# Rows' store, spare rows and slot table between attention and experts: order and form changed

## The chip, the cores and the metric

The kernel runs on one core of a Trainium2 chip. The metric is the time of one execution on the device in microseconds; lower is better.

## The reference

One transformer block in float32 on `x` (16 sequences x 112 tokens x 256), with a context of 16 x 375 x 192. Cut to what is computed:

```python
x = x + tanh(g_xattn) * xattn(layernorm(x), ctx)      # 16 heads of 16, softmax over 375 context rows, Wq Wk Wv Wo
x = x + tanh(g_ffn) * ffn(layernorm(x))
# ffn, on n = 1792 rows:
probs = softmax(xf @ router_w.T)                      # 8 experts
topv, topi = top_k(probs, 2); probs = probs * mask; probs = probs / (probs.sum(-1) + 1e-9)
g = einsum('nd,edf->nef', xf, gate_w) + gate_b        # 256 -> 512
u = einsum('nd,edf->nef', xf, up_w) + up_b
y = einsum('ne,ned->nd', probs, einsum('nef,efd->ned', silu(g) * u, down_w) + down_b)
```

## The kernel before, in words

**Two stages.** `attention` runs over the 16 sequences in a software pipeline, with the context, scores and sums of neighbouring sequences overlapped. It leaves the rows after the first residual in SBUF (`XW`, 112 partitions x 16 sequences x 258 floats; the last two of the 258 are free for two weights per row), the mean and variance of each row (`mv2`) and the router's products (`routed`). On SP's queue it stores these rows to DRAM as `acc_scr` in two pieces: 13 sequences in the pipeline step `NB * i + c == B` (L315), the last three in the step `B + 3` (L318). The experts later add to `acc_scr`, and the end of the kernel copies it to `out`.

**Between the stages** (start of `experts`). VectorE takes the two best experts of each row, writes their weights into `XW` (L1470, semaphore `e_tw`), and from counts and ranks that TensorE sums it works out each choice's place in a list of slots, sorted by expert and padded to whole tiles of 256 slots: 21 tiles (`NT`) of two halves (`TH`), 42 columns (`NH`) of 128. ScalarE meanwhile overwrites the rows in `XW` with the normalised ones, sequence by sequence (L1258, semaphore `s_xn`). SP stores `XW` to DRAM as `xn_scr` in four pieces of four sequences (L1185, semaphore `i_row`). Behind the 1792 rows, `xn_scr` has 256 spare rows, which unused slots point to; GpSimd fills a tile with zeros (L1221) and SP stores it there (L1179, semaphore `i_zero`). An unused slot's choice is multiplied by weights that a spare row holds, and its result is added to a spare row of `acc_scr`, which nobody reads.

**The slot table** says for each slot which row of `xn_scr` it reads. A place `pos` is split into a chunk (its column, `pos // 128`) and an offset (its partition). For each of the two choices `k` there are two factors per row: `chunks` (a one in the chunk's column, and that times the row's value) and `col` (112 x 16 x 128, a one at the offset). 16 matmuls for each choice (L1347) sum their products to the table, the second choice (`k = 1`) first, and VectorE adds the number of a spare row for empty slots (L1522, semaphore `e_slot`). VectorE's order is: `chunks` of the second choice (L1503, L1512), `col` of the second choice (L1517), `chunks` of the first choice (L1503, L1512). `col` of the first choice is made by ScalarE: 16 passes |offset - line| of 128 elements (L1263), then one pass relu(1 - that) over all 2048 (L1266).

**Start of the expert tiles.** GpSimd waits for three things: the four stores of the rows, the store of the zero rows, and the table:

```python
pool.wait_ge(i_row, 16 * (B // WG))
pool.wait_ge(i_zero, 16)
pool.wait_ge(e_slot, 1)
fetch(pool, 0)
```

`fetch` (L1050) gathers the 2 x 128 rows of a tile from `xn_scr` by two indirect DMAs. TensorE turns the tile (L1361), ScalarE and VectorE split it into a high and a low part of 16 bits each, and products with the split gate and up weights follow (L1384), then the down projection (L1399). The loop over tiles keeps TensorE busy to the end; GpSimd adds each tile's result to `acc_scr` by an indirect DMA (L1242).

**Weights.** Gate and up weights (512 KB each, `load`, L1016) come through a ring of three buffers (`raw`), down projections (512 KB each, `load_down`, L1019) go to their place. ScalarE and VectorE split them (L1025, L1030, L1037, L1044). The first ones are issued on SP's queue at the start of `experts`, together with the biases (`braw`, L1176; `dbB`, 1 MB, L1180). SP then stores the rows, issues the third down projection, waits for the first tile's gather (`l_x[0]`) and goes on with the other weights.

**Queues.** SP's instructions run in the order in which they are written in each block; a wait in front of a transfer holds all that come behind it. All of SP's transfers share one queue, GpSimd's gathers have another.

Of the kernel before, what the change touches and what calls it, by code (L numbers as in the profile page):

```python
# [6 lines left out]
F32 = mybir.dt.float32  # L7
# [4 lines left out]
ALU = mybir.AluOpType  # L12
# [15 lines left out]
def build(nc, x, ctx_768, mask, g_xattn, g_ffn, Wq, Wk, Wv, Wo, router_w, gate_w, gate_b, up_w, up_b,  # L28
# [27 lines left out]
    with ExitStack() as whole:  # L56
# [8 lines left out]
        s_acc = [sem(f"attention_stored{u}") for u in range(2)]  # L65
        ident = keep("ident", [128, 128], F32)
# [16 lines left out]
def attention(nc, v):  # L83
# [7 lines left out]
    acc_scr, s_acc = v["acc_scr"], v["s_acc"]  # L91
    CTX = 2 * CK

    with ExitStack() as stack:
# [152 lines left out]
        with nc.Block() as block:  # L247
            @block.sync
            def _(sp):
# [34 lines left out]
                def step(i, c):  # L284
# [28 lines left out]
                    if isinstance(i, int) and NB * i + c == B:  # L313
                        sp.wait_ge(v_x1, B - NB)
                        sp.dma_start(kept_rows[:, 0:B - NB, :], X[:, 0:B - NB, :]).then_inc(s_acc[0], 16)  # L315
# [639 lines left out]
def experts(nc, v):  # L955
# [19 lines left out]
    with ExitStack() as stack:  # L975
# [80 lines left out]
        with ExitStack() as inner:  # L1056
# [8 lines left out]
            zero_rows = tmp("zero_rows", [128, TH, ROWW], F32)  # L1065
# [22 lines left out]
            i_sm, i_row, i_zero = isem("small_in"), isem("rows_written"), isem("zeros_written")  # L1088
            q_c, q_k, q_z = isem("pool_fill"), isem("pool_constants"), isem("pool_zeros")
# [78 lines left out]
        with nc.Block() as block:  # L1168
            @block.sync
            def _(sp):  # L1170
                load(sp, 0)
                load(sp, 1)
                load_down(sp, 0)
                load(sp, 2)
                for j, t in enumerate((gate_b, up_b)):
                    sp.dma_start(braw[:, j, :], t.rearrange("e (f p) -> (e f) p", p=128)).then_inc(i_sm, 16)  # L1176
                load_down(sp, 1)
                sp.wait_ge(q_z, 1)
                sp.dma_start(xn_scr[B * N:B * N + TS, :].rearrange("(h p) w -> p h w", p=128), zero_rows[:]).then_inc(i_zero, 16)  # L1179
                sp.dma_start(dbB[:], down_b.unsqueeze(0).to_broadcast([128, E, DIM])).then_inc(i_db, 16)  # L1180
                rows = xn_scr[0:B * N, :].rearrange("(b i) w -> i b w", i=N)
                sp.wait_ge(e_tw, 2)
                for g in range(B // WG):
                    sp.wait_ge(s_xn, WG * (g + 1))
                    sp.dma_start(rows[:, WG * g:WG * (g + 1), :], XW[:, WG * g:WG * (g + 1), :]).then_inc(i_row, 16)  # L1185
                load_down(sp, 2)
# [7 lines left out]
            def _(pool):  # L1194
# [26 lines left out]
                pool.memset(zero_rows[:], 0.0).then_inc(q_z, 1)  # L1221
                pool.wait_ge(i_row, 16 * (B // WG))
                pool.wait_ge(i_zero, 16)
# [25 lines left out]
            def _(act):  # L1249
# [12 lines left out]
                for b in range(B):  # L1262
                    ins = act.activation(col[:, 0, b, :], line[:], ACT.Abs, bias=offset[:, 0, b:b + 1], scale=-1.0)  # L1263
                ins.then_inc(a_col, 1)
                act.wait_ge(a_col, 1)
                act.activation(col[:, 0].rearrange("i b l -> i (b l)"), col[:, 0].rearrange("i b l -> i (b l)"),  # L1266
# [370 lines left out]
```

## Time and profile before

| | us |
|---|---|
| median of 3 runs | 561.27 |
| lowest and highest | 557.2, 562.57 |
| the profiled execution | 561.69 |
| its span, first to last instruction | 559.9 |

| engine | busy us | share of the span |
|---|---|---|
| TensorE | 475.1 | 85% |
| VectorE | 407.3 | 73% |
| ScalarE | 324.5 | 58% |
| GpSimd | 297.7 | 53% |

The profile is of one execution; its times are microseconds from the start of the span. Busy shares are means over two stages and the stretch between them: TensorE is busy nearly throughout in the attention (to about 318) and in the expert tiles (from about 346), and hardly at all between. The change lies in that stretch.

### The profile page before, as it was taken

The numbers are of one execution on the slowest core, as the hardware profiler recorded it, in microseconds if no ns is written. First come the engines' busy times: TensorE is split into PE (matmuls) and PEld (weight loads), VectorE is DVE, ScalarE is ACT, GpSimd is POOL, SyncE is SP. The second block draws the span as 40 slices with busy tenths as digits, with TensorE's granted clock in tenths as the row PEclk, the third lists the DMA queues.
The fourth block names the chain that finished last, engine by engine and source line by source line (L and its number), as shares of the span: only waits on it lengthen the run. The fifth ranks groups of instructions, "written<-read, shape, count | busy, mean of one in ns | idle before, by whom it ended". The sixth has DMA issues, their size and how long they took to land. (4 is left out here: it accounts for less than half of the span.)

```text
span 559.9 us, 15117 instructions
## 1 busy us (share of the span) xinstructions
PE 475.1 (85%) x4723; PEld 433.4 (77%) x4724; DVE 407.3 (73%) x871; ACT 324.5 (58%) x625; POOL 297.7 (53%) x268
## 2 busy tenths in 40 slices
PE   2986999999999999999988524899899999999920
PEld 1875889998889988989877523698799999999820
DVE  5965889998999989999996486687865545555410
ACT  4642556676676567667555595677855455455510
POOL 5093466665557656655686206144657765654440
PEclk9988999999999999999997555899999999999975
DMA  8566677775567466555403296576734433433333
GB/s 210 148 164 149 158 186 179 185 185 125 136 160 188 108 174 182 131 155 113 99 13 109 70 355 213 186 232 198 142 51 75 73 51 66 66 52 51 39 39 131
DMA packets 69022, 74.88 MB, mean 134 GB/s; under 512 B 28744, under 2 KB 57248, under 8 KB 68784
## 3 DMA queue, kind: packets, MB, share of 16 engines
q1 hardware_dynamic: 60912, 63.23, 42.3%
q0 software_dynamic: 8064, 11.06, 12.1%
q8 instruction: 27, 0.44, 0.3%
q14 instruction: 19, 0.16, 0.1%
HBM read 42.51 MB, written 14.98 MB: 103 GB/s over the span
## 5 line engine op out<-in xcount | busy, mean ns | idle before, releaser
L366 POOL TENSOR_TENSOR PL<-PT 125x448 f16<-125x448 f32 x112 | 109.6, 986 | 104.9 <-ACT PT L499 104.8
L499 ACT ACTIVATE PT<-bank 125x448 f32<-125x448 f32 x192 | 100.9, 543 | 86.1 <-PE bank L630 85.8
L787 DVE TENSOR_REDUCE mx<-bank 112x1 f32<-112x375 f32 x256 | 125.0, 538 | 20.6 <-PE bank L612 19.4
L1242 POOL DMA_INDIRECT acc_scr<-ys,slot_row x42 | 67.0, 1595 | 81.7 <-ACT ys L1316 72.7
L630 PE MATMUL bank<-QS,KS 98*125 98x256 f32 x384 | 82.7, 305 | 4.4 <-DMA QS<-nm 3.4
L612 PE MATMUL bank<-KS,QS 97*112 97x376 f32 x256 | 80.3, 354 | 3.1 <-DMA KS<-bias_scr 1.6
L1569 DVE SCALAR_TENSOR_TENSOR hf<-bank,ub,sg 128x256 f32<-128x256 f32 x84 | 38.4, 482 | 49.7 <-ACT sg L1293 49.6
L1384 PE MATMUL bank<-xH,GH 128*128 128x256 f16 x336 | 65.7, 278 | 6.2 <-DVE xL L1548 3.6
L630 PEld LDWEIGHTS bank<-QS,KS 98*125 98x125 f32 x384 | 63.7, 193 | 6.2 <-DMA QS<-nm 2.9
L1384 PE MATMUL bank<-xL,GH 128*128 128x256 f16 x336 | 65.3, 277 | 0.3 <-issue 0.3
L1384 PE MATMUL bank<-xH,GL 128*128 128x256 f16 x336 | 65.1, 276 | 0.0
L777 DVE TENSOR_TENSOR PL<-PT 125x448 f16<-125x448 f32 x80 | 56.5, 707 | 5.8 <-ACT PT L499 5.4
L1050 POOL DMA_INDIRECT xt<-xn_scr,slot_row x42 | 44.6, 1062 | 27.8 <-DMA xn_scr<-XW 15.3
L1293 ACT ACTIVATE sg<-bank,gb,inv 128x256 f32<-128x256 f32 x84 | 42.8, 561 | 23.8 <-PE bank L1384 18.1
L649 PE MATMUL bank<-VS,PT 125*128 125x49 bf16 x768 | 52.7, 189 | 3.9 <-POOL PL L366 1.9
L649 PE MATMUL bank<-VS,PL 125*128 125x49 bf16 x768 | 51.0, 187 | 0.0
L612 PEld LDWEIGHTS bank<-KS,QS 97*112 97x112 f32 x256 | 45.4, 179 | 7.1 <-DVE mx L787 4.2
L649 PEld LDWEIGHTS bank<-VS,PT 125*128 125x128 bf16 x768 | 38.6, 99 | 15.4 <-issue 3.1
L1316 ACT ACTIVATE ys<-ys,slot_weight 128x256 f32<-128x256 f32 x42 | 19.1, 500 | 43.0 <-DVE ys L1593 43.0
L1384 PEld LDWEIGHTS bank<-xH,GH 128*128 x336 | 32.2, 99 | 12.4 <-issue 7.9
L649 PEld LDWEIGHTS bank<-VS,PL 125*128 125x128 f16 x768 | 38.5, 97 | 0.0
L1580 DVE TENSOR_TENSOR hL<-hf,hH 128x1024 fp32r<-128x1024 f32 x21 | 25.9, 1233 | 16.9 <-ACT hH L1305 12.4
(218 smaller groups left out, 1045.4 us busy)
## 6 DMA issues: line engine op xcount, KB each, us to landing
KS<-kH SPq DMA_DIRECT2D x128, 94.0 KB, 2.2
KS<-kL SPq DMA_DIRECT2D x64, 94.0 KB, 2.2
QS<-q_scr SPq DMA_DIRECT2D x96, 56.0 KB
ctx_sb<-in_ctx SPq DMA_DIRECT2D x16, 281.2 KB
wsq<-in_L_ffn_gate_w SPq DMA_DIRECT2D x8, 512.0 KB, 3.7
wsq<-in_L_ffn_up_w SPq DMA_DIRECT2D x8, 512.0 KB, 4.5
w_raw<-in_L_ffn_gate_w SPq DMA_DIRECT2D x8, 512.0 KB
w_raw<-in_L_ffn_up_w SPq DMA_DIRECT2D x8, 512.0 KB
```

The source lines that it names most:

```text
L366: pool.tensor_tensor(PL[:, 2 * k:2 * k + 2, :, 0:N], PT[:, 2 * k:2 * k + 2, :, 0:N], PH[:, 2 * k:2 * k + 2, :, 0:N], ALU.subtract).then_in ...
L499: act.activation(PT[:, 2 * k:2 * k + 2, :, 0:N].rearrange("p a e i -> p (a e) i"), psST[k % 2][0:JP].rearrange("p (a i) -> p a i", i=NI)[: ...
L612: pe.matmul(psS[hd % SBANKS][0:N, 0:MP], QS[u][0:RM, hd // 2, hd % 2, 0:N], KS[u][0:RM, hd // 2, :], start=True, stop=True).then_inc(p_S, 1)
L630: mm = pe.matmul(psST[k % 2][0:JP, 2 * NI * a:2 * NI * (a + 1)], KS[u][0:RM + 1, p, JP * t:JP * (t + 1)], QS[u][0:RM + 1, p, :, :].rearran ...
L649: mm = pe.matmul(psO[0][:, VW * (hd % 8):VW * (hd % 8 + 1)], P[:, JT * p + t, e, :], VT[:, u, t, hd, :], start=(part == 0 and t == 0), sto ...
L777: dve.tensor_tensor(PL[:, 2 * k:2 * k + 2, :, 0:N].rearrange("p a e i -> p (a e) i"), PT[:, 2 * k:2 * k + 2, :, 0:N].rearrange("p a e i -> ...
L787: dve.tensor_reduce(mx[:, hd:hd + 1], psS[hd % SBANKS][0:N, 0:M], AX.X, ALU.max).then_inc(v_max, 1)
L1050: pool.indirect_dma_start(xt[:, t % XR, k, :], None, xn_scr, bass.IndirectOffsetOnAxis(ap=slot[:, TH * t + k:TH * t + k + 1].bitcast(U32), ...
L1242: pool.indirect_dma_start(acc_scr, bass.IndirectOffsetOnAxis(ap=slot[:, TH * t + k:TH * t + k + 1].bitcast(U32), axis=0), ys[:, u, k, :], ...
L1293: act.activation(sg[:, f, :], bG[f // FB][:, TS * (f % FB):TS * (f % FB + 1)], ACT.Silu, bias=gb[:, bass.ds(e * FC + f, 1)], scale=inv[:, ...
L1384: mm = pe.matmul(bank[:, TS * (f % FB):TS * (f % FB + 1)], w.rearrange("p o f -> p (o f)"), x[:, u, k, :], start=(n == 0 and k == 0), stop ...
L1569: dve.scalar_tensor_tensor(out=hf[:, f, :], in0=bU[f // FB][:, TS * (f % FB):TS * (f % FB + 1)], scalar=ub[:, bass.ds(e1 * FC + f, 1)], in ...
```

## The change

- SP, in the attention: just before the first store to `acc_scr`, a DMA copies 256 x 258 floats of the input `x` (in DRAM) to the spare rows of `xn_scr`, in 128 pieces of 2,064 bytes. GpSimd's tile of zeros, its fill, SP's wait for it and its store go. GpSimd waits for this copy's semaphore instead of `i_zero`.
- SP, in the experts: the two bias loads come first; the four stores of the rows follow the first two gate and up loads and the first down projection; the second down projection, the third load and the down bias come behind the stores, ahead of the third down projection.
- `col` of the first choice: ScalarE's 16 passes give offset - line instead of its absolute value, its second pass goes, and VectorE instead compares all 2048 elements with 0 in one operation, behind `chunks` of the first choice.
- `col` of the second choice: VectorE's one operation on two tensors becomes 16 operations, each comparing `line` with one sequence's offset, a scalar per partition.
- TensorE waits for VectorE's count of finished columns for both choices.

```diff
...
@@ -311,6 +313,10 @@
                         sp.dma_start(f32(QS[u][RM:RM + 1, :, :, 0:N]).rearrange("o q e i -> o (q e) i"),
                                      f32(nm[:])).then_inc(d_m[u], 16)
                     if isinstance(i, int) and NB * i + c == B:
+
+                        sp.dma_start(xn_scr[B * N:B * N + TS].rearrange("r d -> (r d)").rearrange("(p k) -> p k", p=128),
+                                     x.rearrange("b i d -> (b i d)")[0:TS * ROWW].rearrange("(p k) -> p k", p=128)
+                                     ).then_inc(s_spare, 16)
                         sp.wait_ge(v_x1, B - NB)
                         sp.dma_start(kept_rows[:, 0:B - NB, :], X[:, 0:B - NB, :]).then_inc(s_acc[0], 16)
                     if isinstance(i, int) and NB * i + c == B + 3:
...
@@ -1168,21 +1173,19 @@
         with nc.Block() as block:
             @block.sync
             def _(sp):
+                for j, t in enumerate((gate_b, up_b)):
+                    sp.dma_start(braw[:, j, :], t.rearrange("e (f p) -> (e f) p", p=128)).then_inc(i_sm, 16)
                 load(sp, 0)
                 load(sp, 1)
                 load_down(sp, 0)
-                load(sp, 2)
-                for j, t in enumerate((gate_b, up_b)):
-                    sp.dma_start(braw[:, j, :], t.rearrange("e (f p) -> (e f) p", p=128)).then_inc(i_sm, 16)
-                load_down(sp, 1)
-                sp.wait_ge(q_z, 1)
-                sp.dma_start(xn_scr[B * N:B * N + TS, :].rearrange("(h p) w -> p h w", p=128), zero_rows[:]).then_inc(i_zero, 16)
-                sp.dma_start(dbB[:], down_b.unsqueeze(0).to_broadcast([128, E, DIM])).then_inc(i_db, 16)
                 rows = xn_scr[0:B * N, :].rearrange("(b i) w -> i b w", i=N)
                 sp.wait_ge(e_tw, 2)
                 for g in range(B // WG):
                     sp.wait_ge(s_xn, WG * (g + 1))
                     sp.dma_start(rows[:, WG * g:WG * (g + 1), :], XW[:, WG * g:WG * (g + 1), :]).then_inc(i_row, 16)
+                load_down(sp, 1)
+                load(sp, 2)
+                sp.dma_start(dbB[:], down_b.unsqueeze(0).to_broadcast([128, E, DIM])).then_inc(i_db, 16)
                 load_down(sp, 2)
                 sp.wait_ge(l_x[0], 16 * TH)
                 for n in range(WB, 2 * E):
...
@@ -1218,9 +1221,8 @@
                 pool.tensor_copy(row[:], row_i[:]).then_inc(q_k, 1)
                 pool.tensor_copy(spare[:], spare_i[:]).then_inc(q_k, 1)
                 pool.tensor_copy(start[:], start_i[:]).then_inc(q_k, 1)
-                pool.memset(zero_rows[:], 0.0).then_inc(q_z, 1)
                 pool.wait_ge(i_row, 16 * (B // WG))
-                pool.wait_ge(i_zero, 16)
+                pool.wait_ge(v["s_spare"], 16)
                 pool.wait_ge(e_slot, 1)
                 fetch(pool, 0)
...
@@ -1260,11 +1262,8 @@
                 act.wait_ge(e_off, 1)
                 act.wait_ge(q_k, 9)
                 for b in range(B):
-                    ins = act.activation(col[:, 0, b, :], line[:], ACT.Abs, bias=offset[:, 0, b:b + 1], scale=-1.0)
+                    ins = act.activation(col[:, 0, b, :], line[:], ACT.Identity, bias=offset[:, 0, b:b + 1], scale=-1.0)
                 ins.then_inc(a_col, 1)
-                act.wait_ge(a_col, 1)
-                act.activation(col[:, 0].rearrange("i b l -> i (b l)"), col[:, 0].rearrange("i b l -> i (b l)"),
-                               ACT.Relu, bias=ones[0:N, 0:1], scale=-1.0).then_inc(a_col, 1)
                 act.wait_ge(e_sc, 1)
                 high(act, 0)
                 high(act, 1)
...
@@ -1339,10 +1338,7 @@
                 for n, k in enumerate((1, 0)):
                     pe.wait_ge(e_ck, n + 1)
-                    if k == 1:
-                        pe.wait_ge(e_col, 1)
-                    else:
-                        pe.wait_ge(a_col, 2)
+                    pe.wait_ge(e_col, n + 1)
                     for b in range(B):
                         mm = pe.matmul(bI[:, 0:(1 + k) * NH], col[:, k, b, :],
                                        chunks[:, k, b].rearrange("i w h -> i (w h)")[:, 0:(1 + k) * NH],
...
@@ -1514,8 +1510,13 @@
                                       ).then_inc(e_ck, 1)
                     if k == 1:
                         dve.wait_ge(e_off, 1)
-                        dve.tensor_tensor(col[:, 1], line[:].unsqueeze(1).to_broadcast([N, B, 128]),
-                                          offset[:, 1, :].unsqueeze(2).to_broadcast([N, B, 128]), ALU.is_equal
+                        for b in range(B):
+                            ins = dve.tensor_scalar(col[:, 1, b, :], line[:], offset[:, 1, b:b + 1], None, ALU.is_equal)
+                        ins.then_inc(e_col, 1)
+                    else:
+                        dve.wait_ge(a_col, 1)
+                        dve.tensor_scalar(col[:, 0].rearrange("i b l -> i (b l)"),
+                                          col[:, 0].rearrange("i b l -> i (b l)"), 0.0, None, ALU.is_equal
                                           ).then_inc(e_col, 1)
                 dve.wait_ge(t_tab, 1)
```

## Rows read from the trace of the kernel before

**Rows 1.** Chain of waits, in order of time, 318 to 350 (start us, us, what).

```profile
323.15 5.50 ACT XW L1258 x11
...
328.68 9.38 DMA xn_scr<-XW
...
338.34 1.17 POOL xt L1050
...
339.81 3.59 DMA xt<-xn_scr,slot_row
...
347.90 5.33 another core or an unknown queue
```

**Rows 2.** SP's queue in order of time: start us, us to issue, line, out<-in, count.

```profile
293.17 0.58 SPq L315 DMA_DIRECT2D acc_scr<-XW  x1
...
318.70 0.40 SPq L1016 DMA_DIRECT2D w_raw<-in_L_ffn_gate_w  x1
...
320.71 0.49 SPq L1176 DMA_DIRECT2D braw<-in_L_ffn_gate_b  x1
...
323.09 0.38 SPq L1179 DMA_DIRECT2D xn_scr<-zero_rows  x1
...
325.37 3.62 SPq L1185 DMA_DIRECT2D xn_scr<-XW  x4
329.02 2.28 SPq L1019 DMA_DIRECT2D DL<-in_L_ffn_down_w  x1
```

**Rows 3.** DMA issues of the whole run: count, KB each, median us to landing.

```profile
xn_scr<-XW SPq DMA_DIRECT2D x4, 451.5 KB, 9.6
...
dbB<-in_L_ffn_down_b SPq DMA_DIRECT2D x1, 1024.0 KB, 7.9
...
acc_scr<-XW SPq DMA_DIRECT2D x1, 336.0 KB, 2.8
```

**Rows 4.** Stretches of 1 us: busy time by engine, granted clock, DMA share, GB/s.

```profile
336.00:337.00 1.00, 0.61 (x16) 0.48 (x14) 0.35 (x4) 1.00 (x2) 0.00 (x0) 0.50 1.09 311
...
338.00:339.00 1.00, 0.00 (x0) 0.00 (x0) 0.97 (x5) 0.98 (x2) 0.66 (x1) 0.50 0.21 74
```

**Rows 5.** VectorE in order of time, 329 to 337.

```profile
329.91 0.86 DVE L1512 TENSOR_TENSOR chunks<-chunks,k_value 112x672 f16<-112x672 f16 x1
330.68 2.28 DVE L1517 TENSOR_TENSOR col<-line,k_offset 112x2048 bf16<-112x2048 bf16 x1
332.88 0.85 DVE L1503 TENSOR_TENSOR chunks<-line,k_chunk 112x672 f16<-112x672 bf16 x1
333.77 0.86 DVE L1512 TENSOR_TENSOR chunks<-chunks,k_value 112x672 f16<-112x672 f16 x1
336.65 0.20 DVE L1522 TENSOR_TENSOR slot_row<-bank,spare 128x42 int32<-128x42 f32 x1 [2.02 <-PE bank L1347]
```

**Rows 6.** ScalarE and TensorE in order of time, 328.9 to 336.7.

```profile
328.93 4.78 ACT L1263 ACTIVATE col<-line,k_offset 112x128 bf16<-112x128 bf16 x16 [0.28 <-DVE k_offset L1497]
333.74 2.00 ACT L1266 ACTIVATE col<-col,ones 112x2048 bf16<-112x2048 bf16 x1
...
335.89 0.72 PE L1347 MATMUL bank<-chunks,col 112*128 112x42 f16 x16 [1.50 <-ACT col L1266]
```

**Rows 7.** VectorE by line and shape (busy us, mean ns); a run of reductions.

```profile
L787 DVE TENSOR_REDUCE mx<-bank 112x1 f32<-112x375 f32 x256 | 125.0, 538 | 20.6 <-PE bank L612 19.4 <-ACT tg L567 0.4 <-issue 0.3
...
L895 DVE TENSOR_SCALAR xn<-XW,mv,rstd 112x256 f32<-112x256 f32 x4 | 1.4, 410 | 0.0
...
L1490 DVE TENSOR_SCALAR k_mid<-k_pos 112x32 f32<-112x32 f32 x1 | 0.2, 180 | 0.0
...
L1495 DVE TENSOR_SCALAR k_tile<-k_near 112x32 f32<-112x32 f32 x1 | 0.2, 173 | 0.0
...
L1478 DVE TENSOR_SCALAR c_int<-c_cnt 112x8 int32<-112x8 f32 x1 | 0.2, 171 | 0.0
...
283.38 4.18 DVE L787 TENSOR_REDUCE mx<-bank 112x1 f32<-112x375 f32 x9
```

More of the change, by code:

```diff
@@ L65, in build @@
         s_acc = [sem(f"attention_stored{u}") for u in range(2)]
+        s_spare = sem("spare_rows")
         ident = keep("ident", [128, 128], F32)
@@ L91, in attention @@
     acc_scr, s_acc = v["acc_scr"], v["s_acc"]
+    xn_scr, s_spare, TS, ROWW = (v[k] for k in "xn_scr s_spare TS ROWW".split())
     CTX = 2 * CK
@@ L1064, in experts @@
             braw = tmp("braw", [E * FC, 2, 128], F32)
-            zero_rows = tmp("zero_rows", [128, TH, ROWW], F32)
             half = tmp("half", [128, E], F32)
@@ L1086, in experts @@
             chunks = tmp("chunks", [N, 2, B, 2, NH], F16)
-            i_sm, i_row, i_zero = isem("small_in"), isem("rows_written"), isem("zeros_written")
-            q_c, q_k, q_z = isem("pool_fill"), isem("pool_constants"), isem("pool_zeros")
+            i_sm, i_row = isem("small_in"), isem("rows_written")
+            q_c, q_k = isem("pool_fill"), isem("pool_constants")
             t_n, t_rw, t_cnt, t_rank, t_tab = (isem(n) for n in (
```

## Prediction, before the change was run

> **What bounds the kernel now.** I read first the chain of waits, in order of time, because a change in one stage is worth only what the chain shows there. Between the attention and the experts it leaves the engines: ScalarE writes the normalised rows, the fourth rows' store is issued at 328.68 and lands 9.38 us later, and only then (338.34) does GpSimd start the gather of the first expert tile, whose second half lands at 343.40 [rows 1]. So each microsecond by which this first gather starts earlier is worth one at the end, as long as nothing else comes in its place: the loop over expert tiles behind it is a fixed amount of work.
>
> Second, SP's queue: why does a store of 451.5 KB take 9.4 us? SP issues nine transfers from 318.70 on, the zero rows at 323.09 among them, and the stores, from 325.37 on, stand behind all of them; a store of 336 KB into an empty queue lands in 2.8 us [rows 2, 3]. The queue drains at 311 GB/s with its engines full, and is all but empty in 338 to 339 [rows 4].
>
> Third, what GpSimd would wait for if the rows were early: the slot table, the third of its conditions. VectorE writes it at 336.65 for 0.20 us [rows 5], so it is there at 336.85, only 1.21 us before the rows' 338.06 (328.68 + 9.38). It waits for 16 small matmuls at 335.89, and these for ScalarE's second pass over the columns, which ends at 335.74 [rows 6]. **So reordering the stores alone is worth at most 1.2 us; the rest hangs on the price of the table.**
>
> **The change, part by part.**
>
> *Stores ahead of later loads.* Ahead of the stores stay the two bias loads and three weight loads, 1.57 MB, instead of some 4.0 MB. The stores' issue times don't move, since SP already waits there for the row weights and then for ScalarE, to 328.68 [rows 1, 2]. At 0.311 MB/us the store of 2.8 us spent 1.1 on its bytes and 1.7 on the way. So the three stores ahead of the last, 4.5 us of bytes, run from about 327.1 to 331.6, and the last ends near 333.0; alone in an empty queue it would end near 331.9 [rows 3, 4]. Both lie 4 us or more ahead of the table. What is late next is therefore the table.
>
> *Moved transfers.* Bias loads first: two issues, the first 0.49 us [rows 2], so the first weights come 1 us later, near 326, while ScalarE reads them after its column work, at 333.7 at the earliest. Second down projection, third gate load, down bias and third down projection, 2.6 MB, go behind the stores and end near 333.0 + 8.4 = 341.4 at the same rate; the first wanted of them is read after the first tile's gather. On SP nothing queues behind them but loads that wait for that gather anyway. I cost this at nothing; the cover is the gather, and what it costs if these bytes and the gather collide is a rival below.
>
> *Spare rows.* GpSimd's fill and SP's wait for it go: no gain, GpSimd idles there and SP then waits until 325.37 regardless [rows 2]. The new copy of 258 KB is issued just before the store at 293.17, which took SP 0.58 us to issue [rows 2]; it delays that store by the copy's 0.6 us of issue and about 0.8 us of bytes, and ScalarE reads on that store's landing some 20 us later. GpSimd's new wait for the copy has 40 us of slack. Price nothing; the last block's running maxima are issued ahead of it on the queue.
>
> *Columns of the first choice.* ScalarE's sixteen passes (4.78 us from 328.93) keep their price with another function, and the second pass of 2.00 us [rows 6] goes; they end at 333.71, and VectorE instead makes one comparison over the same 112x2048.
>
> *Columns of the second choice.* One two-tensor comparison, which holds VectorE from 330.68 to the next start at 332.88, 2.20 us [rows 5], becomes sixteen comparisons with a scalar per partition, 128 elements each. The trace has neither new form. Nearest for the sixteen is the other single-tensor operation with per-partition scalars: four of 256 elements busy for 1.4 us at 0.410 each, so start to start (1.4 - 0.41)/3 = 0.33 us; nine reductions of 375 in 4.18 us at 0.538 each give 0.455 [rows 7]. That is 1.05 ns per element, one element a cycle, and 0.33 - 128 x 1.05 ns = 0.196 us for 128 elements: 16 x 0.196 = 3.14 us. Low end: the constant part alone, 0.062 x 16 = 1.0 us. I take 3.14, the nearest row.
>
> The Trainium skill (VectorE: DVE Perf Modes, "The perf-mode tier table") gives a single-tensor scalar operation on fp32 in SBUF two elements a cycle and on bf16 four. The four operations of 256 fp32 elements ran at one, so the trace does not bear that out for scalars read per partition; for bf16 no row shows it.
>
> For the one large comparison, with a constant, the nearest are scalar operations with constants: 171 ns at 8 elements, 173 and 180 at 32 [rows 7], so 5.5/24 = 0.23 ns per element and 0.171 + 2040 x 0.23 ns = 0.64 us. Ends: 0.17 (no cost per element) and 2.28 (the two-tensor comparison of this tile [rows 5]). I take 0.64. By the page's table (693 ns for 2048 bf16 elements) it would be 0.05 us more.
>
> *The sum.* VectorE enters the sixteen at 330.68 as before; the two operations on the table's other factor, next in its order, start at 330.68 + 3.14 = 333.82 and 334.71 (0.89 apart, as before), and the large comparison at 335.48 (0.77 apart, as between 329.91 and 330.68) [rows 5], when ScalarE is long done. It ends at 336.12. As before, 0.15 us to the matmuls, 0.76 from those to the slot write, 0.20 for it [rows 5, 6]: 337.23, against 336.85 now. So the table gets 0.4 us later, not earlier. GpSimd starts 0.28 us behind its last condition (338.06 to 338.34): 337.51, or 0.83 us earlier. VectorE's and ScalarE's weight splitting behind it has 4 us to spare before the first tile's products. The profiled execution took 561.69 us (span 559.9): it would take 560.9. It stands 0.42 above the median of the runs, 561.27; on the median's scale **560.4 us**.
>
> **The rivals.**
>
> *The sixteen are fast.* If the per-partition scalar costs no speed, each takes 0.062 + 128 x 0.23 ns = 0.09 us, all 1.46. The large comparison then starts at 333.80, just behind ScalarE's 333.71, ends at 334.44, the table is there at 335.55 and the gather starts at 335.83: 2.5 us gained, 558.8. For it: the tensors are 2-byte and the small rows with constants rise slowly. Against: the row of 256. The page above is this rival's rule. Chance 0.28.
>
> *Slower: all comparisons at one element a cycle.* Then the large one takes 2.28, the table comes at 335.48 + 2.28 + 1.11 = 338.87, later than the rows now, and the gather starts at 339.15: 0.8 us lost, 562.1. It decides from 1.47 us on (338.06 - 1.11 - 335.48). For it: every long VectorE operation in these rows runs so. Against: the small rows with constants. Chance 0.08.
>
> *The gather meets the weights.* Now the queue is empty when the gather starts [rows 1, 4]; after, the 2.6 MB are still under way, to 341.4. If the gather's 264 KB have to wait them out, they land after 0.9 us of bytes and at most the 1.7 on the way, at 344.0: 0.6 later than now, 561.9. Against: 264 KB is little to interleave. Chance 0.12. The Trainium skill (DMA: Bandwidth & Descriptors, "Queues, rings and completion order") says that a DMA engine takes queues in turn, a packet each, by which the gather would lose only part of this; no row here separates the two.
>
> *The wait inside the first tile moves.* The chain has 5.33 us at 347.90 in which ScalarE waits for something the trace doesn't name [rows 1]. ScalarE's program gets shorter and the loads around it shift, so this wait may shrink or grow; between 0 and 5.33 gained I take half: 557.7. Chance 0.10.
>
> *The change doesn't do what it says*, the stores not landing early, would leave 561.3. Nothing in the queue speaks for it. Chance 0.02.
>
> **How the numbers follow.** The forecast has 0.40. The runs of one kernel spread from 557.2 to 562.57, more than any case moves; about 1%, 5.6 us, is also what can be told from no change. The range takes in all cases and most of that spread: 557.0 to 563.0. Within 1% lie all cases: 0.88. Faster by more needs a vanished wait beside fast columns, or a lucky spread: 0.08. Slower by more: only the spread or something not seen: 0.04.
>
> **What would show it.** Rows' stores landing within 5 us of issue, at 331.5 to 333; GpSimd's first gather waiting for the slot write and no longer for the stores; that write at 337 (335.4 if the sixteen are fast, 338.7 if all are slow); sixteen comparisons 0.196 us apart; the large one near 0.64; the first gather landing some 5 us behind its start. I am wrong if the stores still end the wait, if the gather takes over 6 us, or if the expert tiles' stretch changes its length.

## The result

The changed kernel takes **558.48 us** (median of 20 runs, lowest 555.25) against 560.31 for the kernel before on the same chip (median of 20): ratio 0.9965, 95% interval 0.995 to 0.998, so 1.8 us less. One of the 20 runs took 624.68 us at a mean granted clock (the share of TensorE's full speed that the chip allows) of 0.73 instead of 0.93, and the ratio leaves it out. The profiled execution took 559.12, its span is 557.4. The forecast was 560.4 in a range of 557.0 to 563.0, 0.83 below the first three runs' 561.27, with most of the chance on no change beyond 1%.

Times "into the stretch" below count from GpSimd's first instruction behind the attention, 318.70 in the profile of before and 319.50 in that of after. This start itself moves between 314.5 and 322.8 from one profiled execution to another, whatever the kernel, so spans aren't compared without it.

SP's queue after the change, in order of time (start us, us to issue, line, out<-in, count), against [rows 2]:

```profile
319.50 0.33 SPq L1177 DMA_DIRECT2D braw<-in_L_ffn_gate_b  x1
...
321.32 0.47 SPq L1025 DMA_DIRECT2D DL<-in_L_ffn_down_w  x1
326.17 3.63 SPq L1185 DMA_DIRECT2D xn_scr<-XW  x4
329.85 1.45 SPq L1025 DMA_DIRECT2D DL<-in_L_ffn_down_w  x1
331.33 1.54 SPq L1022 DMA_DIRECT2D w_raw<-in_L_ffn_gate_w  x1
332.92 0.54 SPq L1188 DMA_DIRECT2D dbB<-in_L_ffn_down_b  x1
333.50 0.49 SPq L1025 DMA_DIRECT2D DL<-in_L_ffn_down_w  x1
```

The rows' stores now have three weight loads ahead of them and 2.6 MB behind. The list of DMA issues of the same stretch (count, KB each, median us to landing), against [rows 3]:

```profile
xn_scr<-XW SPq DMA_DIRECT2D x4, 451.5 KB, 5.8
dbB<-in_L_ffn_down_b SPq DMA_DIRECT2D x1, 1024.0 KB, 8.3
```

A store of the rows lands in 5.8 us instead of 9.6. The last one was issued near 329.5 and took 6.4: the rows are in DRAM by 335.9, 16.4 us into the stretch, where they were there at 19.4 before. Stretches of 1 us (busy by engine, granted clock, DMA share, GB/s), against [rows 4]:

```profile
326.00:327.00 1.00, 1.00 (x11) 1.00 (x12) 0.73 (x4) 1.00 (x4) 0.00 (x0) 0.50 0.10 35
328.00:329.00 1.00, 0.08 (x1) 0.00 (x0) 0.93 (x3) 1.00 (x3) 0.00 (x0) 0.50 1.01 274
340.00:341.00 1.00, 0.00 (x0) 0.00 (x0) 1.00 (x2) 0.00 (x0) 1.00 (x1) 0.50 1.02 368
```

The queue is empty when the stores begin, and it is full while the gather runs, where before it was all but empty. VectorE in order of time, against [rows 5]:

```profile
331.48 2.68 DVE L1514 TENSOR_SCALAR col<-line,k_offset 112x128 bf16<-112x128 bf16 x16
...
335.74 0.69 DVE L1518 TENSOR_SCALAR col<-col 112x2048 bf16<-112x2048 bf16 x1
337.33 0.20 DVE L1523 TENSOR_TENSOR slot_row<-bank,spare 128x42 int32<-128x42 f32 x1 [0.90 <-PE bank L1343]
```

The sixteen comparisons hold VectorE for 2.60 us (331.48 to the next start at 334.08), the large one for 0.69. The slot write starts 17.83 into the stretch, 17.95 before. The chain of waits, 334 to 360 (start us, us, what), against [rows 1]:

```profile
337.33 0.21 DVE slot_row L1523
...
337.61 0.85 issue
338.46 1.17 POOL xt L1056
339.63 0.30 issue
339.94 3.46 DMA xt<-xn_scr,slot_row
...
343.44 1.13 PE bank L1357 x4
...
346.06 4.66 PE bank L1380 x24
350.73 0.44 PE bank L1357 x4
351.16 5.24 PE bank L1380 x48
```

The gather no longer waits for the stores but for the table, and starts 0.93 us behind it (337.53 to 338.46), 18.96 into the stretch instead of 19.64. The 5.33 us in which ScalarE waited for something unnamed are gone. From the tile's landing on the chain is TensorE's.

### The profile page after: what moved, and what is told of

Read it like the earlier page. It is cut to its first block and busy times, and to the rows that moved or that the text cites. A ratio compares the mean times of both kernels' runs of the same rounds, so it can differ in the third digit from the quotient of the medians.

```text
span 557.4 us, 15131 instructions
## 1 busy us (share of the span) xinstructions
PE 476.7 (86%) x4723; PEld 435.1 (78%) x4724; DVE 407.9 (73%) x887; ACT 322.2 (58%) x624; POOL 298.0 (53%) x267
## 5 line engine op out<-in xcount | busy, mean ns | idle before, releaser
L618 PE MATMUL bank<-KS,QS 97*112 97x376 f32 x256 | 81.5, 360 | 2.6 <-DVE mx L793 1.8
L1056 POOL DMA_INDIRECT xt<-xn_scr,slot_row x42 | 45.6, 1086 | 27.6 <-DVE slot_row L1523 15.1
L655 PEld LDWEIGHTS bank<-VS,PT 125*128 125x128 bf16 x768 | 38.6, 99 | 15.3 <-issue 2.8
```

The source lines that it names most:

```text
L618: pe.matmul(psS[hd % SBANKS][0:N, 0:MP], QS[u][0:RM, hd // 2, hd % 2, 0:N], KS[u][0:RM, hd // 2, :], start=True, stop=True).then_inc(p_S, 1)
L655: mm = pe.matmul(psO[0][:, VW * (hd % 8):VW * (hd % 8 + 1)], P[:, JT * p + t, e, :], VT[:, u, t, hd, :], start=(part == 0 and t == 0), sto ...
L1056: pool.indirect_dma_start(xt[:, t % XR, k, :], None, xn_scr, bass.IndirectOffsetOnAxis(ap=slot[:, TH * t + k:TH * t + k + 1].bitcast(U32), ...
```

## The experiments

One table for all, us into the stretch. "Last weights" is the landing of the last transfer issued ahead of the gather (issue of the third down projection plus its time to landing). "Tile there" is TensorE's first transpose of it, "third tile" is ScalarE's first work on it (the high part of its rows). From there on all kernels are alike: the next 18 tiles take 157.4 to 157.8 us in every profile. Each ratio is to runs of the kernel before on the same chip; the medians are from several chips.

| run | median us (runs) | ratio to before | gather starts | last weights | tile there | third tile |
|---|---|---|---|---|---|---|
| before | 560.31 (20) | | 19.64 | | 24.75 | 42.54 |
| before_again | 560.73 (1) | | 20.20 | | 26.03 | 40.93 |
| after | 558.48 (20) | 0.9965 [0.995, 0.998] | 18.96 | 23.0 | 23.94 | 39.18 |
| after_again | 559.28 (1) | | 18.97 | 23.6 | 24.41 | 39.33 |
| e1_order | 556.97 (10) | 0.9957 [0.9934, 0.998] | 19.07 | 23.0 | 23.74 | 39.10 |
| e2_table | 559.37 (12) | 0.9985 [0.996, 1.0011] | 20.01 | | 25.88 | 41.56 |
| e3_wait | 557.80 (12) | 0.9969 [0.9945, 0.9993] | 18.32 | 22.9 | 23.63 | 39.80 |
| e4_two_tensor | 557.53 (12) | 0.9981 [0.9955, 1.0008] | 18.56 | 22.7 | 23.46 | 39.61 |
| e5_both | 559.27 (12) | 0.9982 [0.9965, 1.0] | 17.93 | 23.4 | 23.79 | 39.96 |
| e6_split_late | 564.84 (1) | | 18.97 | 22.7 | 23.50 | 41.51 |
| e7_gather_first | 562.97 (10) | 1.006 [1.0038, 1.0082] | 17.92 | | 22.21 | 45.19 |
| e8_gather_first_busy | 561.88 (12) | 1.0038 [1.0017, 1.006] | 17.93 | | 22.26 | 44.15 |
| e9_after_busy | 557.89 (9) | 0.9955 [0.9925, 0.9984] | 18.96 | 23.9 | 24.69 | 39.34 |
| e10_both_busy | 555.99 (12) | 0.9931 [0.9907, 0.9956] | 17.92 | 24.6 | 24.99 | 38.79 |

**Which part pays: the transfers or the table?** e1_order has the new order of transfers and the copy in DRAM with the old columns, e2_table the new columns with the old transfers:

```diff
 e1_order: the changed kernel, and
-    ins = act.activation(col[:, 0, b, :], line[:], ACT.Identity, bias=..., scale=-1.0)      # and VectorE's 16 + 1 comparisons
+    ins = act.activation(col[:, 0, b, :], line[:], ACT.Abs, bias=..., scale=-1.0)           # and the Relu pass, the two-tensor comparison
 e2_table: the kernel before, with that edit the other way round
```

> The reordered transfers and the copied spare rows alone, with the columns of the kernel before. Times are counted from the first transfer of the experts' block (318.70 before, 319.50 after). Path theory (only the start of the first gather counts): the rows land near 16.5, the old table is written at 18.15, and GpSimd starts 0.9 behind it, at 19.05, against 19.64 before and 18.96 after: 0.6 us under before, ratio 0.999. Rival (most of the gain comes from the wait inside the first tile, in which ScalarE stood until 353.2 before and not after): if the moved transfers end that wait, the whole 1.8 us or more is here, ratio 0.9965 or less, and ScalarE's first gate pass comes 6 us behind the first product as in the kernel after, not 7.3.

> The new columns and comparisons alone, with the transfers and the zero rows of the kernel before. Path theory: the rows' stores still land last, near 19.4 from the first transfer of the experts' block, the gather starts at 19.6 as before, ratio 1.000. Rival: if the wait inside the first tile goes with the table's edit (a shorter ScalarE program), the kernel gains 2 us or more with a gather that starts no earlier, ratio 0.9965.

Measured: e1_order has the whole gain (0.9957), e2_table none that can be told (0.9985, the interval takes in 1). The path theory had 0.999 for e1_order and missed; the rival had this ratio, but its reason, the wait inside the first tile, falls with before_again below. In e2_table the gather still waits for the stores and starts at 20.01. The order of the transfers is what pays; the new columns bring the slot write forward by 0.1 us (17.83 against 17.93 in e1_order), and nothing that the time shows.

**Why does GpSimd start 0.93 us behind the table instead of 0.28?** Theory: the wait that stands first in the code is carried by the gather itself, the two others by an instruction of their own ahead of it; in the kernel before the wait that ended last was the first one, after the change it is one of the others.

```diff
 e3_wait: the changed kernel, and
+    pool.wait_ge(e_slot, 1)
     pool.wait_ge(i_row, 16 * (B // WG))
     pool.wait_ge(v["s_spare"], 16)
-    pool.wait_ge(e_slot, 1)
```

> The kernel after, with GpSimd's three waits in another order, so that the table's wait sits on the gather itself and those for the stores on an instruction ahead of it. In the kernel after the table was written at 337.53 and the gather started at 338.46, 0.93 behind; before, the stores' wait sat on the gather and it started 0.28 behind it. Theory: the 0.65 us between is the start of the gather behind a separate wait; the gather starts 0.28 behind the table and the kernel gains 0.65 us on the one after, ratio to before 0.9953. Rival: the 0.9 us is GpSimd's own time to start behind a long idle time or behind a table it reads, and nothing changes: 0.93, ratio 0.9965.

The chain of e3_wait, 334 to 340 (start us, us, what):

```profile
337.05 0.21 DVE slot_row L1523
337.26 0.28 issue
337.55 1.17 POOL xt L1056
```

0.28 of issue instead of 0.85 and a step of the queue: the theory holds, by the order of three lines. But the tile is there only 0.3 earlier, the third tile starts 0.5 to 0.6 later than in the two profiles of the changed kernel, and the time (0.9969) is not the 0.9953 expected but that of the changed kernel.

**The sixteen comparisons against the old one.** e4_two_tensor takes the two-tensor comparison of the kernel before for the second choice and keeps the rest; e5_both has that and e3_wait's order.

```diff
 e4_two_tensor: the changed kernel, and
-    for b in range(B):
-        ins = dve.tensor_scalar(col[:, 1, b, :], line[:], offset[:, 1, b:b + 1], None, ALU.is_equal)
+    dve.tensor_tensor(col[:, 1], line[:].unsqueeze(1).to_broadcast([N, B, 128]),
+                      offset[:, 1, :].unsqueeze(2).to_broadcast([N, B, 128]), ALU.is_equal)
```

> The kernel after, with the second choice's columns by one comparison of two tensors, as before, instead of sixteen. The sixteen took 2.60 us from start to the next start, the one 2.20. Path theory: the table and the gather come 0.4 us earlier than in the kernel after, ratio to before 0.9958. Rival: the table is not on the path, or what comes behind it is bound by the weights still under way until 342; then the gather's second half lands no earlier and the ratio stays 0.9965.

> The kernel after with both edits that each moved the gather forward: the table's wait on the gather itself and the two-tensor comparison. Path theory: the table at 17.4 + 0.2 from the start of the experts' block, the gather 0.28 behind, at 17.9, 1.0 us before the kernel after, ratio to before 0.995. Rival: what follows the gather takes the gain back (in both single edits the second tile's products began at 33.2 to 33.4, as in the kernel after): 33.3 again, and a ratio of 0.9967.

One operation on two tensors holds VectorE for 2.21 us, sixteen with a scalar for 2.60: the slot write comes 0.40 earlier (17.43). So this part of the change alone is a loss on the table's path. Both shortenings together bring the gather to 17.93, 1.0 earlier than in the changed kernel, and the tile is there at 23.79, no earlier than in e3_wait or e4_two_tensor. The time is 0.9982, if anything above that of the changed kernel. A gain of 1 us on what the prediction called the path had gone.

**The two kernels once more.** Was the 5.33 us wait of before's first tile the change's gain?

> The kernel before, profiled a second time. In its first profile ScalarE's first gate pass came 7.32 us behind the first product of the first tile, in the profiles of the kernel after, of the reordered transfers alone, of the new table alone, of the other order of waits and of the two-tensor comparison 4.84 to 5.47. If the long wait belongs to the kernel before, it is 7 us again; if it was one execution's, it is near 5, and the second tile's products begin near 35.5 from the start of the experts' block instead of 37.1.

> The kernel after, profiled a second time. If its stretch is as steady as the five profiles so far say, the gather starts 18.9 to 19.1 us from the start of the experts' block, its second half lands 4.7 to 5.0 later, and the second tile's products begin at 33.2 to 33.5.

ScalarE's first activations of the first tile in the repeated kernel before, with the wait ahead of them in brackets:

```profile
352.25 1.02 ACT L1293 ACTIVATE sg<-bank,gb,inv 128x256 f32<-128x256 f32 x2 [2.06 <-PE bank L1384]
```

The wait is 2.06 us, and TensorE ended it, not an unknown queue. The long wait was of that one execution. The repeated changed kernel has its weights 0.6 us later than the first time, and its tile 0.5 later. Against this repetition the change brings the third tile forward by 1.6 us (40.93 to 39.33), against e2_table by 2.2 to 2.4; the medians differ by 1.8. Against the first profile it would be 3.4.

**Where do these 1.6 us come from?** From the two profiles: the gather starts 1.23 earlier; its two instructions take 2.70 us instead of 3.89 (start of the first to end of the second), 1.19 less; and the tile is there 2.74 us behind them instead of 1.94, 0.80 more. GpSimd in the repeated kernel before, in order of time:

```profile
339.30 1.76 POOL L1050 DMA_INDIRECT xt<-xn_scr,slot_row  x1 [15.85 <-DMA xn_scr<-XW]
341.37 1.82 POOL L1050 DMA_INDIRECT xt<-xn_scr,slot_row  x1 [0.30 <-issue]
343.49 0.95 POOL L1050 DMA_INDIRECT xt<-xn_scr,slot_row  x1 [0.30 <-issue]
```

Most such instructions take 0.95. The slow ones lie beside VectorE's splitting of the first weights, from 338.74 to 342.35 there. To test that, e6_split_late holds VectorE's first splits back until the tile has landed (which makes the kernel slower in any case):

```diff
 e6_split_late: the changed kernel, and
+    dve.wait_ge(l_x[0], 16 * TH)
     low(dve, 0)
     low(dve, 1)
     down_low(dve, 0)
```

> The kernel after, with VectorE's first three splits of weights held back until the first tile has landed. One of GpSimd's gather instructions takes 1.8 to 2.0 us instead of 0.95 to 1.2 in every profile, while these splits (3.6 us, two tensors in SBUF each) run: the second half of the first tile in the kernel before, the next tile's first in the kernel after. If the splits slow the gathers, none of the first three takes over 1.25 us here and the first tile lands at most 4.7 us behind its start. If the transfers under way or the gather's own queue do it, one of 1.8 us or more stays. The splits then hold up the first products, by up to 2 us, so the time says nothing.

GpSimd, and then VectorE, in e6_split_late in order of time:

```profile
343.27 0.97 POOL L1056 DMA_INDIRECT xt<-xn_scr,slot_row  x1 [0.30 <-issue]
344.54 0.95 POOL L1056 DMA_INDIRECT xt<-xn_scr,slot_row  x1 [0.31 <-issue]
...
347.05 1.36 POOL L1056 DMA_INDIRECT xt<-xn_scr,slot_row  x1 [0.30 <-issue]
348.71 2.03 POOL L1056 DMA_INDIRECT xt<-xn_scr,slot_row  x1 [0.30 <-issue]
```

```profile
346.31 2.48 DVE L1043 SCALAR_TENSOR_TENSOR GL<-w_raw,sc,GH 128x1024 f16<-128x1024 f32 x2 [3.85 <-DMA xt<-xn_scr,slot_row]
348.70 1.22 DVE L1050 TENSOR_TENSOR DL<-DL,DH 128x1024 fp32r<-128x1024 f32 x1
```

The slow instructions moved with the splits: the third took 2.00 in the changed kernel and 0.95 here, and 2.03 is now the one that starts with the down projection's split. Not every instruction beside a split is slow, though: in e5_both the second gather lies beside the first split and takes 0.97, and the third 2.00. So an earlier start can pay twice, where the first tile's two gathers get out of the splits' way.

**Where does the gain of an earlier gather go?** In all nine profiles in which the 2.6 MB are under way during the gather, the tile is there 0.4 to 0.9 us behind the landing of the last weights (table), for gathers that start anywhere from 17.92 to 19.07. In the changed kernel that is also when the gather alone would be through: 1.78 to 1.94 us behind its second instruction with an empty queue, 2.28 here, 3.41 in e5_both. So the two limits nearly coincide, and a still earlier gather would wait for the weights. e7_gather_first puts them behind it:

```diff
 e7_gather_first: e5_both, and
-    load_down(sp, 1); load(sp, 2); sp.dma_start(dbB...); load_down(sp, 2)
     sp.wait_ge(l_x[0], 16 * TH)
+    load(sp, 2); load(sp, 3); load_down(sp, 1); sp.dma_start(dbB...); load_down(sp, 2); load_down(sp, 3)
```

> The kernel with both shortenings of the gather's start (e5_both) and, besides, SP's wait for the first tile's gather put ahead of all transfers that follow the rows' stores: 2.6 MB that were under way during the gather now start behind it (third and fourth gate and up loads, then the second down projection, the down bias, the third and fourth down projections). Theory (the gather meets the weights): in e5_both the first tile was there 3.41 us after its second gather was issued, in the kernel before and its repetition, where the queue was empty, 1.78 and 1.94. So here it should come 1.9 us after it: TensorE turns the tile at 17.93 + 2.44 + 1.9 = 22.3 us into the stretch instead of 23.79, the first tile's products start at 24.9 instead of 26.41. Rival A (the late landing has another reason): 23.8 and 26.4 as in e5_both. For the time: if the clock that TensorE is granted does not matter, the second tile's products start 1.5 us earlier than in e5_both, at 32.1, and the time is 556.5 to 557.5 against 559.65 before; rival B (the granted clock rises at about 30 to 32 us into the stretch whatever came before, and eats it): products of the first tile take 5.5 us or more, the second tile's start stays at 32.8 to 33.5 and the time at 557.5 to 558.5.

TensorE's first transposes, and ScalarE's waits by what ended them (us in total, times, longest), in e7_gather_first:

```profile
338.82 1.12 PE L1359 MATMUL bank<-ident,xt 128*128 128x128 f32 x4 [4.83 <-DMA xt<-xn_scr,slot_row]
```

```profile
ACT GH L1031 <- DMA w_raw<-in_L_ffn_gate_w: 6.8, 2, 4.2
ACT DH L1036 <- DMA DL<-in_L_ffn_down_w: 4.0, 1, 4.0
```

The tile is there at 22.21, 1.85 us behind the second gather, as the theory had it to 0.1. The DMA packets show the wait itself. In the 2.2 us that begin 0.6 us behind the end of the first gather instruction, e7_gather_first and then e10_both_busy (below; the same gather, with the weights under way) moved these packets (queue, packets, MB, share of 16 engines):

```profile
q0 software_dynamic: 96, 0.26, 47.4%
```

```profile
q1 hardware_dynamic: 421, 0.82, 97.4%
```

q0 is the queue of GpSimd's gathers, q1 that of SP's transfers. Alone, the first tile's gather is through in this time; beside the weights not one of its packets moved. But e7_gather_first's time rose to 1.006: ScalarE then waits 10.8 us for the weights of the second and third expert, which it takes up in the first two tiles. Neither theory nor rival had that. The transfers behind the stores are not spare work, they are due within the first two tiles.

**And the clock.** From the first tile's first product to ScalarE's first activation of it 5.47 us pass in e3_wait, e4_two_tensor and e5_both, 4.84 in the changed kernel and 4.52 in its repetition. Stretches in e5_both (PE, PEld, DVE, ACT, POOL, granted clock, DMA share, GB/s):

```profile
349.98:350.98 1.00, 1.00 (x7) 0.75 (x5) 1.00 (x1) 0.00 (x0) 0.85 (x1) 0.50 1.06 406
350.98:351.98 1.00, 1.00 (x7) 0.88 (x6) 0.17 (x1) 0.12 (x1) 0.84 (x1) 0.50 0.88 183
351.98:352.98 1.00, 1.00 (x10) 0.92 (x9) 0.40 (x1) 1.00 (x3) 0.11 (x1) 0.90 0.93 334
```

TensorE has been at its products without a pause since 346.39, at a granted clock of 0.50 (the lower level, 1.2 GHz), and gets 1.00 (2.4 GHz) only in the third of these. In the repeated changed kernel the products start at 346.31 and the clock is at 0.87 in 349.28 to 350.28. That an earlier tile is worked on at half clock for longer would fit these five profiles, but it isn't shown: in e1_order the products start at 26.36 into the stretch, as in e5_both (26.41), and 4.96 us pass; in e2_table they start at 28.50, later than in all of these, and 5.27 pass. What the half clock costs can be tested. Three kernels keep TensorE busy in the gap with products that nobody reads:

```diff
 e8 (on e7_gather_first), e9 (on the changed kernel): n = 10; e10 (on e5_both): n = 16
     mm.then_inc(t_tab, 1)
+    pe.wait_ge(s_h, 1)
+    for _ in range(n):
+        pe.matmul(bN[:, 0:512], GH[:, 0, 0, 0, 0:128], GH[:, 0, 0, 0, :], start=True, stop=True)
...
     turn(i, c)        # the first tile only
+    for _ in range(4): the same product
```

> e7_gather_first, and TensorE busy in the gap: ten products of 128x512 behind the slot table's products and four behind the first tile's transposes, whose results nobody reads. They fit into the gap (4.3 us of 4.4 at half clock, 1.7 us of 1.5 at half clock or 0.9 at full). Theory (half clock at the start of the expert tiles is what takes the gain back): the clock is granted at 1.00 before or shortly after the first tile's products start, these take about 2.8 us instead of 5.5, the wait between them and the activations shrinks and the second tile's products start 1.5 to 2.7 us earlier than in e7_gather_first; time 1.5 to 2.7 us below that kernel's. Rival: the clock stays at 0.50 until some 3 to 6 us behind the first tile's own products; then nothing changes against e7_gather_first but 0.2 us lost behind the transposes.

> The changed kernel and nothing but the fourteen products that nobody reads. Theory (half clock): first tile's products 2.8 us instead of 4.5 to 4.8, second tile's products at 31 to 32 us into the stretch instead of 33.5; time 1.5 to 2.5 us below that of the changed kernel, 556 to 557. Rival: the clock rises when it did, 33.5 and 558.5 as before.

> e5_both with TensorE busy in the gap (16 products of 128x512 behind the slot table's products, four behind the first tile's transposes, results unread) and the weights' transfers where the changed kernel has them. In e9_after_busy ten such products ended 2.6 us ahead of the tile and the granted clock stayed at 0.50 through the first half of the first tile's products; in e8_gather_first_busy, where the transposes followed 0.60 us behind, it was 1.00 from the transposes on and the first tile's 24 products took 2.66 us, but there ScalarE waited for weights that came late. Sixteen last 5 to 6.9 us, to 22.5 to 24.2 us into the stretch; the tile is there at about 23.5. Theory (half clock takes back what an earlier gather gains): the clock is 1.00 when the first tile's products start, these take 2.7 us instead of 5.47, the wait ahead of the first activations nearly goes, and the second tile's products start at 31 to 32 us instead of 33.6, the time is 1.5 to 2.5 us below e5_both's 559.27, at 557 or a little under. Rival A (the clock falls back in the pause of 1.5 us or is not raised at all): 33.6 or 0.5 later, 559 to 560. Rival B (the weights of the second and third expert set the pace right behind): the first tile's products are short, but ScalarE then waits for a transfer instead of TensorE, and the second tile's start moves by under 0.7 us, with no difference in the time.

e9_after_busy, then e10_both_busy, in the same columns:

```profile
338.60:339.60 1.00, 1.00 (x3) 0.15 (x1) 1.00 (x2) 0.00 (x0) 0.69 (x2) 0.50 0.95 329
340.60:341.60 1.00, 0.00 (x0) 0.00 (x0) 0.15 (x1) 0.00 (x0) 0.97 (x1) 0.50 0.13 45
345.60:346.60 1.00, 1.00 (x6) 0.70 (x5) 0.55 (x1) 0.85 (x2) 0.95 (x1) 0.50 1.04 366
```

```profile
338.12:339.12 1.00, 1.00 (x4) 0.42 (x3) 1.00 (x2) 0.00 (x0) 1.00 (x1) 0.50 1.04 362
339.12:340.12 1.00, 1.00 (x6) 0.32 (x4) 0.98 (x1) 0.00 (x0) 0.69 (x2) 0.97 0.88 338
344.12:345.12 1.00, 0.84 (x8) 0.74 (x9) 0.23 (x3) 1.00 (x2) 0.70 (x2) 1.00 0.97 359
```

With ten products (e9_after_busy) the engine stops at 339.7, the clock is still 0.50 in the first tile's products, and the third tile starts at 39.34, as in the changed kernel (39.18 and 39.33); the time (0.9955) is not told apart from it: the rival's outcome. The same ten in e8_gather_first_busy ended 0.4 us earlier in the stretch, and there the clock was 0.95 in 339.70 to 340.70, right behind them; so their number alone doesn't decide, and with one profile each it stays open what does. With sixteen the clock rises while they run and stays up over the pause of 1.78 us to the transposes. The weights and with them the tile were 1.2 us later in this execution, so the first tile's products start later than in e5_both (27.16 into the stretch against 26.41); they take 2.65 us (344.28 to the next transposes at 346.93) instead of 5.09 (346.39 to 351.48), and the third tile starts 1.17 earlier. e10_both_busy's 555.99, ratio 0.9931 [0.9907, 0.9956], is the lowest of all kernels here; its interval is clear of e5_both's, not of e1_order's, e9_after_busy's or the changed kernel's. How much of it is the clock is not settled: the second tile's products start at 33.44 against e5_both's 33.59, where 31 to 32 was expected, since ScalarE now waits 0.8 and 1.4 us for weights (rival B's sign); the third tile's start accounts for 1.2 of the 2.9 us between the two ratios (0.0051 of 560 us), and the two kernels ran on two chips. Of the 4.8 us between the two spans 2.9 lie in the attention, where the code is the same, and 0.8 behind the third tile. In e8_gather_first_busy the clock was up as well, and the late weights still put the third tile at 44.15 (45.19 in e7_gather_first) and the time at 1.0038.

## Why the prediction was right or wrong

**What bounds the kernel.** Right as far as it went: the gather's start was the path, and the transfers' order moved it. That each microsecond of it is worth one at the end is the step that failed. It holds down to a start near 19.0 us into the stretch. For starts from 18.6 down to 17.9 the tile is there at 23.5 to 23.8, hardly earlier than in the changed kernel (23.94), since it comes with the end of the weights under way (e3_wait, e4_two_tensor, e5_both); without them it is there at 22.21 (e7_gather_first). Half clock then doubles the time of the first products (e10_both_busy); that it lasts longer for an earlier tile isn't shown.

**Stores ahead of later loads.** They were to land by 333.0, 14.3 into the stretch; they landed at 16.4. The step gave the stores the whole rate and let the queue run in order. The queue was empty at 326 to 327, and from 328 on it moved 274 GB/s, with the transfers issued from 329.85 on in it before the last store was through. In e7_gather_first and e8_gather_first_busy nothing is issued behind the stores until the gather is through, and the last one lands at 15.1 and 15.3: so 1.0 to 1.2 of the 2.1 us come from the transfers behind, and 0.8 to 1.0 are there without them. It cost nothing, since the table was later still (17.9 to 18.0).

**Moved transfers at no cost.** Their end was put at 341.4, 22.7 into the stretch; 23.0 and 23.6 were measured. No cost is right for the changed kernel only nearly: the tile is there 2.28 and 2.74 us behind the second gather instead of 1.78 and 1.94, so 0.3 to 1.0. The rival in which *the gather meets the weights* is the mechanism that e5_both and e7_gather_first show; its place was right, its price (0.6 later than before) was wrong for the change, since the weights end early enough. The Trainium skill (DMA: Bandwidth & Descriptors, "Queues, rings and completion order") has a DMA engine take queues in turn, by which the gather would lose part of the rate and not wait for the end. In e10_both_busy the tile came 4.6 us behind the second gather, 0.4 behind the last weights, and for 2.2 us none of the gather's packets moved. In the 1 us behind that both queues moved, 0.22 MB of the gather's and 0.15 of SP's, as taking turns would have it. Why its packets came so late stays open.

**Spare rows at no cost.** Held as far as the stretch goes: the copy landed in 4.7 us, and e1_order, which has it, puts the slot write at 17.93 into the stretch, as before. Whether it delays the attention by the 1.4 us of issue and bytes that the prediction puts on the store behind it can't be told, since the stretch starts anywhere from 314.5 to 322.8.

**The large comparison.** 0.69 us, taken at 0.64. The figure of the Trainium skill (VectorE: DVE Perf Modes, "The perf-mode tier table"), 693 ns for 2048 elements of bf16, agrees with the measured 687. The rival in which all comparisons run at the slow rate (2.28 us for this one) is thereby out.

**The sixteen comparisons.** 0.162 us each from start to start, 2.60 in all; taken at 0.196 and 3.14. The mis-sized step is the row it was taken from, 256 elements of float32 with two scalars per partition; the fast rival had 0.09 and 1.46. With this term at 2.60 the table comes 0.1 earlier than before, as measured, and not 0.4 later.

**GpSimd's start behind its last condition.** Taken at 0.28 from the one row there was; 0.93 measured. This is the term that failed for a reason: the wait that ends last had changed its place among the three, and with it the instruction that carries it (e3_wait). By luck the two errors nearly cancel: 0.5 too late and 0.65 too early make a gather at 18.96, against 18.81 predicted (337.51 less 318.70).

**The sum.** 0.83 us forecast, 1.8 measured. Part of the difference is the profile it was made against: its gather at 19.64 was early, 20.20 and 20.01 are those of before_again and e2_table, so the gain of the start was 1.05 to 1.23. The other part is a term that the sum lacked, the length of the gather's own instructions beside VectorE's splits (1.19 less, of which 0.80 was lost again, with the weights under way). Together that is 1.4 to 1.6 of the 1.8, whose interval goes from 1.1 to 2.8.

**The wait inside the first tile moves.** It did in the two profiles compared, 5.08 to 2.54 ahead of ScalarE's first activations, but the repeated kernel before had 2.06. What it was in that one execution stays open; it is no part of the change.

**The chances.** The change is within 1%, as 0.88 of the chance had it. The rival with fast columns gives 558.8, close to what was measured, but by a table that would have been there 1.3 us earlier than before; it was 0.1 earlier.

## What to carry to other kernels

When a wait is moved off the path, ask three things of the next one: which instruction carries it, what shares its resource at the new time (a port, a queue), and on what clock the engine behind it starts. Measure from a landmark behind the last edit and from one ahead of it: here the third tile's start, counted from the stretch's own start, agreed within 0.15 us between the two profiles of the changed kernel, while whole runs of one kernel spread over 5 us. And repeat the profile before a wait in it is taken for a property of the kernel.

## What the runs showed of the hardware that was not expected

- The first of several waits in GpSimd's code sat on the gather itself (0.28 us from the condition to the start), the others on an instruction ahead (0.93).
- GpSimd's gather instruction takes 0.95 us (the first of the stretch 1.17 without them), and often 1.2 to 2.0 beside VectorE's operations on two tensors in SBUF. The Trainium skill (GPSIMD Engine Reference, "1. Specifications") says that GpSimd shares its SBUF interfaces with VectorE and contends with operations that read two tensors there; e6_split_late agrees with that; the second gather of e5_both, 0.97 us beside the first split, shows no delay.
- A gather of 0.26 MB was through in the 2.2 us that begin 0.6 us behind its first instruction, with SP's queue empty (e7_gather_first); with that queue moving 0.82 MB in the same time, no packet of it moved (e10_both_busy).
- A clock raised in the gap stayed at 1.00 over a pause of 1.78 us (e10_both_busy); the first tile's 24 products took 2.65 us there and 5.09 at 0.50 (e5_both).
